# Two batches instead of one in a pass of the engines' loop

**Profiler page.** One profiled execution on the slowest core, in us unless ns is written; L12 is line 12 of the kernel. 1 busy time (PEld: TensorE's weight loads), 2 busy tenths in 40 slices (PEclk: granted clock), 3 DMA queues, 4 the chain that ended last, 5 costly groups with the idle time before them and its releaser, 6 DMA issues.

```text
span 2582.1 us, 36409 instructions
## 1 busy us (share of the span) xinstructions
PE 2531.9 (98%) x12800; PEld 2160.3 (84%) x12800; DVE 2044.4 (79%) x2826; ACT 1293.9 (50%) x2255; POOL 1318.1 (51%) x1166
## 2 busy tenths in 40 slices
PE   6999999999999999999999999999999999999997
PEld 5888888888888888888888888888888888888886
DVE  8878788777888777887878887778878788787873
ACT  4545455545455454545454554545444454545454
POOL 4555555454554555544545545455445554454563
PEclk8999999999999999999999999999999999999999
DMA  4001111001111011110111110111101111001110
GB/s 175 17 18 49 50 49 42 33 27 50 49 45 38 18 50 50 49 42 26 33 50 50 42 42 17 50 50 51 37 22 41 50 51 41 26 33 49 50 34 25
DMA packets 57800, 110.89 MB, mean 43 GB/s; under 512 B 7040, under 2 KB 7040, under 8 KB 57088
## 3 DMA queue, kind: packets, MB, share of 16 engines
q1 hardware_dynamic: 57600, 108.31, 12.5%
HBM read 74.73 MB, written 33.55 MB: 42 GB/s over the span
## 4 chain that ended last, share of the span: by engine, by line
PE 96%; DVE 1%; issue 1%; POOL 1%; ACT 0%; DMA 0%; SPq 0%; ACTq 0%; POOLq 0%
PE bankB L806 13%; PE bankB L808 13%; PE bankB L807 13%; PE bankA L789 13%; PE bankA L790 13%; PE bankA L791 13%; PE bankB L854 5%; PE bankB L856 5%; PE bankB L855 5%; PE bankB L832 2%; DMA wrkv_f<-in_w_rkv 0%; DVE att_f L662 0%; DVE gate L654 0%; POOL t L347 0%; DVE st L674 0%
## 5 line engine op out<-in xcount | busy, mean ns | idle before, releaser
L789 PE MATMUL bankA<-x_hi,wrkv_hi 128*128 128x512 f32 x1536 | 606.6, 395 | 32.7 <-DVE x_lo L610 20.1
L790 PE MATMUL bankA<-x_lo,wrkv_hi 128*128 128x512 f32 x1536 | 602.7, 392 | 0.0
L791 PE MATMUL bankA<-x_hi,wrkv_lo 128*128 128x512 f32 x1536 | 602.3, 392 | 0.0
L654 DVE RECIPROCAL gate<-gate 128x512 f32<-128x512 f32 x128 | 429.2, 3353 | 4.4
L789 PEld LDWEIGHTS bankA<-x_hi,wrkv_hi 128*128 128x128 f32 x1536 | 291.0, 189 | 93.1 <-issue 31.7
L316 POOL TENSOR_TENSOR att_f<-att_f,gate 128x512 f32<-128x512 f32 x128 | 207.8, 1624 | 290.1 <-DVE att_f L667 290.1
L791 PEld LDWEIGHTS bankA<-x_hi,wrkv_lo 128*128 128x128 f32 x1536 | 290.6, 189 | 61.5
L790 PEld LDWEIGHTS bankA<-x_lo,wrkv_hi 128*128 128x128 f32 x1536 | 290.9, 189 | 57.1
L470 ACT ACTIVATE y<-y,shift,rstd 128x512 f32<-128x512 f32 x128 | 97.0, 806 | 413.2 <-POOL shift L334 413.2
L341 POOL TENSOR_TENSOR xr_lo<-xr_f,xr_hi 128x1024 fp32r<-128x1024 f32 x64 | 153.9, 2405 | 282.0 <-ACT xr_hi L483 282.0
L325 POOL TENSOR_TENSOR ve<-mv,eps_ln 128x2 f32<-128x2 f32 x128 | 65.5, 511 | 448.1 <-DVE mv L680 448.1
(11 more groups left out here) (88 smaller groups left out, 5979.9 us busy)
## 6 DMA issues: line engine op xcount, KB each, us to landing
x_f<-in_xT SPq DMA_DIRECT2D x128, 256.0 KB, 4.0
y<-in_x SPq DMA_DIRECT2D x128, 256.0 KB, 2.7
out<-t SPq DMA_DIRECT2D x128, 256.0 KB, 2.0
wrkv_f<-in_w_rkv SPq DMA_DIRECT2D x3, 768.0 KB, 6.9
wo_f<-in_w_o SPq DMA_DIRECT2D x1, 1024.0 KB, 10.3
wr_f<-in_w_r SPq DMA_DIRECT2D x1, 1024.0 KB, 12.3
wk_f<-in_w_k SPq DMA_DIRECT2D x1, 1024.0 KB, 14.2
wv_f<-in_w_v SPq DMA_DIRECT2D x1, 1024.0 KB, 15.9
```

The costliest lines, as they stand in the source:

```text
L654: dve.reciprocal(gate[:, c % 2], gate[:, c % 2]).then_inc(rec_made, 1)
L789: pe.matmul(bank[:], w_hi, x_hi[:, h], start=(h == 0), stop=False)
L790: pe.matmul(bank[:], w_hi, x_lo[:, h], start=False, stop=False)
L791: last = pe.matmul(bank[:], w_lo, x_hi[:, h], start=False, stop=(h == NC - 1))
```

**Starting point.**

- median of 3 runs: 2581.31 us (2580.98 to 2583.85)
- profiled execution, its own time: 2583.88 us
- its span: 2582.1 us
- mean granted TensorE clock: 0.992 of full
- VectorE / ScalarE / GpSimd busy: 2044.4 / 1293.9 / 1318.1 us
- busy DMA queue for data, share of 16 engines: 12.5%
- instruction fetches, two queues: 115 packets, 1.88 MB and 85 packets, 0.70 MB

**Computes.**

```python
def attn(x, W_rkv, b_rkv, W_o, b_o, nu_log, gamma_log):
    r, k, v = split(x @ W_rkv + b_rkv, 3)
    r = sigmoid(r); k = exp(k); kv = k * v
    nu = exp(nu_log); gamma = exp(nu_log + gamma_log) - 1; lam = exp(-nu)
    u1[t] = lam * u1[t-1] + kv[t]          # along time, per channel
    u2[t] = lam * u2[t-1] + k[t]
    return ((u1 + gamma * kv) / (u2 + gamma * k + 1e-6) * r) @ W_o + b_o

def ffn(x, W_r, W_k, W_v, mu_r, mu_k):
    x_prev = x shifted by one token, zero first
    xr = mu_r * x + (1 - mu_r) * x_prev
    xk = mu_k * x + (1 - mu_k) * x_prev
    return sigmoid(xr @ W_r.T) * (square(relu(xk @ W_k.T)) @ W_v.T)

x = layernorm(x + attn(x, ...))
out = layernorm(x + ffn(x, ...))
```

**Modification.** A pass of the loop holds the steps of two batches, eight instead of four. Seven steps are written out ahead of the loop, the loop has three passes, and the last step and the drain stay as they are. This goes for all five engines, since all use `steps`. (The diff also drops the parentheses around a pair in four places, which changes nothing.)

```diff
+UNIT = 2
@@ class Step
     def block(self):
-        return self.s if self.batch is None else self.batch * self.per_batch + self.s
+        return self.s if self.batch is None else self.batch * (UNIT * self.per_batch) + self.s
     def count(self, per_step, n):
         if self.batch is None:
             v = per_step * self.s + n
             return v if v > 0 else None
-        return self.batch * (per_step * self.per_batch) + (per_step * self.s + n)
+        return self.batch * (per_step * UNIT * self.per_batch) + (per_step * self.s + n)
@@ def steps
-            for s in range(per_batch - 1):
+            for s in range(UNIT * per_batch - 1):
                 step(Step(per_batch, s=s, blocks=blocks))
-            with eng.Fori(1, batches) as batch:
-                for j in range(-1, per_batch - 1):
+            with eng.Fori(1, batches // UNIT) as batch:
+                for j in range(-1, UNIT * per_batch - 1):
                     step(Step(per_batch, batch=batch, j=j, blocks=blocks))
             step(Step(per_batch, s=blocks - 1, blocks=blocks))
```

More of the change, by code:

```diff
@@ L91, in program @@
     batches = blocks // per_batch
-    assert len(SLOTS) % NBANK == 0 and (3 * NC) % NBANK == 0 and per_batch % 2 == 0
+    assert len(SLOTS) % NBANK == 0 and (3 * NC) % NBANK == 0 and per_batch % 2 == 0 and batches % UNIT == 0
     x_rows = x.rearrange("(n p) h -> n p h", p=P)
@@ L355, in step @@
             def step(s):
-                s1, s2 = (s.back(1), s.back(2))
+                s1, s2 = s.back(1), s.back(2)
                 first = s.batch is None and s.s == 0
```

**After the run.** Run time stayed within half a per cent, down by 0.30%.

The changed kernel takes 2574.89 us, the median of 10 runs (2573.10 to 2576.48); the kernel before, on the same chip, 2581.83 us (10 runs). The ratio is 0.9970 with a 95% interval of 0.9960 to 0.9979: 6.9 us, or 0.3%, faster. The forecast was 2573.8 us in a range of 2570.0 to 2578.5.

The account below looks back on a forecast made before the run. The prediction took TensorE, busy for 2531.9 of 2582.1 us, to set the end. Four fewer jumps back at about 1.88 us each save 7.5 us: 2581.3 - 7.5 = 2573.8 us, range 2570.0 to 2578.5.

Parts of the forecast that it names:

- TensorE's jumps are what counts: TensorE, 96% of the chain of waits: its jumps back fall from six to two, saving 7.5 us; other engines have room.
- they sit in six waits for "issue", 316 us apart: TensorE, 529 to 2113 us: 9.7 us idle before a block's first projection matmul, 1.34 to 1.99 us per jump back.
- nothing else of the change matters: All engines: work, buffers, waits and order stay; only the waits' values in four more blocks become constants; no gain counted for these.
- the longer code could wait for its instructions: Loop and straight code, 6400 TensorE instructions a pass: two 6 us jumps, one 2 us wait, about 2584 us; slower, chance 0.05.
- The price of a jump: Jump at 529 us: 1.89 us by matmul starts, 0.26 over its idle record; about 1.88 us each, 7.5 us for four.

**Why the prediction was right, and where its sums were short.**

The change leaves three passes of eight steps instead of seven of four in a hardware loop that wraps the whole work of all engines. Measured: 6.9 us or 0.3% faster, 2581.8 to 2574.9 us. The cause is that TensorE jumps back to the loop's beginning twice instead of six times; it is the engine that sets the end, and at each jump it stands idle for 1.3 to 2.0 us though no semaphore holds it.

- **That TensorE's jumps are what counts** was right and is shown. With long passes for TensorE alone the kernel took 2574.2 us, the whole gain; with long passes for the four other engines and short ones for TensorE 2581.8 us, none of it.
- **That they sit in six waits for "issue", 316 us apart, and that the changed kernel keeps two** was right: 9.7 us in six waits became 3.6 us in two.
- **That nothing else of the change matters** (constants instead of register sums, the longer body) was right. With two jumps, passes as short as before and 19 steps written out ahead, the kernel took 2574.25 us, the same as the changed kernel.
- **That the longer code could wait for its instructions**, the way in which it might have ended slower, did not come about. With fifteen steps written out and a single pass of sixteen TensorE had no wait from 200 to 2420 us, and the time was 2569.5 us, the lowest of all.
- **The price of a jump, 1.88 us for each of the six, hence 7.5 us for four**, was the term that was mis-sized. It was read at one jump and carried to the others by their idle records. For three of the four jumps taken away it comes near: the two traces, laid side by side matmul by matmul, gave 1.89, 1.71 and 1.62 us. The fourth, at 2113 us, gave 3.81 us, since behind it the matmuls started 0.43 us apart instead of 0.23 for about 3.4 us: TensorE ran at its lower clock, which costs 1.6 us that no idle record holds. The same happened behind the jump at 1795 us, which is kept, in both kernels. By the starts of the matmuls around and behind them, all jumps together cost 14.6 us before and 5.8 us after, where the forecast had 11.3 and 3.8.
- **That the number came close all the same was in part luck.** The four jumps gave 9.0 us instead of 7.5; but the two that stay cost 0.25 us more than before, 0.6 us was lost ahead of the first jump and 0.8 us behind the last, and the forecast had none of these. That leaves 7.4 us between the spans of the two profiles, and 6.9 us between the medians. Why the beginning and the drain differ stays open.
- **The same short price failed again in the experiments**, visibly: 1.7 us a jump led to expect 2570 us or more without jumps, and 1.74 to 1.95 us a jump at most 2595 us with thirteen of them. Measured were 2569.5 and 2601.3 us, 1.95 us a jump from six to none and 2.8 us a jump from six to thirteen.

What TensorE waits for at a jump is not shown by a run of its own, but the traces point at the fetch of its instructions. The row of one of the two queues that fetch instructions reads so in the kernels with no, two, six and thirteen jumps of TensorE (packets, MB, share): first without jumps, then after, before, and with thirteen.

```profile
q8 instruction: 102, 1.67, 0.3%
```
```profile
q8 instruction: 107, 1.75, 0.3%
```
```profile
q8 instruction: 115, 1.88, 0.3%
```
```profile
q8 instruction: 136, 2.23, 0.4%
```

That is 2.2 to 2.6 packets of 16 KB more for each jump, and the count follows TensorE alone: 107 packets where only TensorE had long passes, 115 where only the others had. The times of these packets go with the waits. At each of the 31 jumps of all profiles one packet of this queue starts 0.3 to 1.0 us before the last matmul of the old pass does, and takes 0.88 to 1.50 us. The first matmul of the new pass starts 1.61 to 1.77 us after that packet has ended, every time, while the distance of the starts around the jump runs from 1.62 to 2.27 us. Before the change, the packet at 529 us starts 0.92 us before that last matmul, takes 1.17 us, and the distance is 1.91 us; the one at 2113 us starts only 0.33 us before it, takes 0.96 us, and the distance is 2.25 us. This is the queue at the jump at 529 us in the kernel before (from 528 to 530 us; packets, MB, share of 16 engines' time, here 1.2 us of one), and the DMA packets around the same seam, now without a jump, in the kernel after (528.6 to 530.6 us):

```profile
q8 instruction: 1, 0.02, 3.7%
```
```profile
DMA packets 0, 0.00 MB, mean 0 GB/s; under 512 B 0, under 2 KB 0, under 8 KB 0
```

The Trainium skill, "Runtime: NRT & Kernel Launch", section "Instruction fetch mechanics", says that instructions are fetched ahead in sequence only, and that a taken branch out of the part at hand waits for a fetch by DMA. The packets and the wait at each jump agree with that. What fills the 1.61 to 1.77 us between the packet's end and the first matmul stays open.

**What to carry to other kernels.**

Where one engine is busy for 98% of the time or more, look at the waits that end in "issue" at regular distances: each jump back of a hardware loop on that engine cost 2.0 us here, 3.6 where the clock fell behind it, and the jumps of the engines with slack cost nothing. Writing out more of the loop takes them away, down to 2569.5 us with none; what counts is the number of jumps, not how many steps have constants, and a shorter body of two or four steps was no cheaper for TensorE to go back in. Price such a gap by the starts of the matmuls on both sides and of the twenty behind it, and do so for each of the gaps, since the row of waits has only the idle part.

**What the runs showed of the hardware that was not expected.**

An idle stretch of about 2 us can bring TensorE's granted clock down to 1.2 GHz. Over all profiles 7 of 31 jumps were followed by a stretch of matmuls 0.43 us apart, of about 3.4 us. The distance of the starts around those seven was 2.11 to 2.27 us; behind jumps of 2.06 us and less it never happened, and of the jumps from 2.11 us up seven had it and five did not (2.13, 2.14, 2.18, 2.21 and 2.26 us). The fall does not always begin at once: at 690 us with thirteen jumps four matmuls ran at the old pace first. In the windows of the kernel before, the clock dips with it: 0.95 from 2113 to 2150 us against 1.00 from 2050 to 2113 us (columns: us from the start, TensorE's busy us and matmuls, granted clock, DMA share, GB/s):

```profile
2050.00:2113.00 63.00, 63.00 (x333) 1.00 0.13 43
2113.00:2150.00 37.00, 35.03 (x152) 0.95 0.05 16
2150.00:2200.00 50.00, 50.00 (x271) 1.00 0.16 54
```

A jump back need not bring a fetch. The other of the two queues that fetch instructions does not follow TensorE: it moved 85 packets whether TensorE's passes were short or long. With passes of two steps for all engines it moved nothing from 400 to 2400 us, where twelve of the thirteen jumps lie; in the kernel before, with passes of four steps, it moved 70 packets there. TensorE's queue fetched in both. The rows of the two queues from 400 to 2400 us (packets, MB, share), before:

```profile
q8 instruction: 94, 1.54, 0.3%
q14 instruction: 70, 0.57, 0.1%
```

With passes of two steps the second row is missing:

```profile
q8 instruction: 112, 1.84, 0.4%
```

That the other engines still hold so short a body when they jump back is the likely reading, and is not shown by itself; whether a body shorter than two steps would spare TensorE its wait was not tried.
